# A kernel of attention, experts and sphere convolutions: how z is loaded, and where the projection's operands are kept

**Profiler page.** How to read it: one execution, slowest core, us unless ns; L and a number is a source line. 1 busy time by engine, 2 the same in 40 slices (tenths; PEclk the granted TensorE clock), 3 DMA queues, 4 the chain that set the end, 5 groups by cost and what they waited for, 6 DMA issues and landing times. The chain is left out here.

```text
span 2438.7 us, 36116 instructions
## 1 busy us (share of the span) xinstructions
PE 2147.6 (88%) x13392; PEld 1456.9 (60%) x13392; DVE 1401.5 (57%) x2092; ACT 984.1 (40%) x1813; POOL 1032.1 (42%) x692
## 2 busy tenths in 40 slices
PE   4997699999778999959699989999999957995998
PEld 3787544444664444414377877877877845663676
DVE  6443567775355777614334435435445458995995
ACT  2320045555003555523344535535445425533451
POOL 3420346773014776413122323313323328863983
PEclk9998789999887999979799999999999978997999
DMA  8649501110760111054534244244343247736782
GB/s 323 217 189 232 142 23 40 53 40 19 191 175 29 43 40 40 27 199 160 186 110 158 87 143 143 87 143 140 106 143 111 84 121 219 215 93 160 206 230 68
DMA packets 138252, 313.16 MB, mean 128 GB/s; under 512 B 17162, under 2 KB 28298, under 8 KB 129898
## 3 DMA queue, kind: packets, MB, share of 16 engines
q1 hardware_dynamic: 119914, 277.41, 36.6%
q10 hardware_dynamic: 18176, 33.56, 3.9%
HBM read 226.34 MB, written 71.99 MB: 122 GB/s over the span
## 5 line engine op out<-in xcount | busy, mean ns | idle before, releaser
L878 DVE TENSOR_REDUCE at_nm<-at_ps_a 128x1 f32<-128x512 f32 x512 | 326.1, 678 | 178.6 <-PE at_ps_a L732 178.6
L1280 DVE TENSOR_TENSOR ml_f_low<-ml_f,ml_f_high 128x512 fp32r<-128x512 f32 x128 | 177.3, 1385 | 389.9 <-ACT ml_f_high L1255 389.9
L1329 POOL TENSOR_TENSOR ml_ht_low<-ml_hf,ml_ht_high 128x512 fp32r<-128x512 f32 x128 | 166.1, 1298 | 544.6 <-ACT ml_hf L1252 544.6
L822 ACT ACTIVATE at_pt<-at_ps_c 128x512 f32<-128x512 f32 x512 | 278.0, 595 | 231.3 <-PE at_ps_c L749 231.3
L1251 ACT ACTIVATE ml_ht_high<-ml_ps_h,ml_b1t 128x512 fp32r<-128x512 f32 x128 | 88.2, 689 | 378.0 <-PE ml_ps_h L1190 330.6
L1201 PE MATMUL ml_ps_o<-ml_f_high,ml_ht_high 128*128 128x512 f32 x512 | 201.4, 393 | 21.7 <-DVE ml_f_low L1280 11.9
L1190 PE MATMUL ml_ps_h<-ml_xt_high,ml_f_high 128*128 128x512 f32 x512 | 205.0, 400 | 10.4 <-issue 7.0
L1190 PE MATMUL ml_ps_h<-ml_xt_high,ml_f_low 128*128 128x512 f32 x512 | 201.7, 394 | 0.0
L1190 PE MATMUL ml_ps_h<-ml_xt_low,ml_f_high 128*128 128x512 f32 x512 | 201.6, 394 | 0.0
L1201 PE MATMUL ml_ps_o<-ml_f_high,ml_ht_low 128*128 128x512 f32 x512 | 199.9, 390 | 0.0
L1201 PE MATMUL ml_ps_o<-ml_f_low,ml_ht_high 128*128 128x512 f32 x512 | 199.7, 390 | 0.0
(11 more groups left out here) (225 smaller groups left out, 5332.1 us busy)
## 6 DMA issues: line engine op xcount, KB each, us to landing
ml_f<-in_L_conv_fc_weight SPq DMA_DIRECT2D x64, 1024.0 KB, 4.9
cv_z<-z_scratch SPq DMA_DIRECT2D x104, 384.0 KB, 7.7
z_scratch<-pj_z SPq DMA_DIRECT2D x64, 384.0 KB, 2.4
at_ts<-at_q SPq DMA_DIRECT2D x64, 256.0 KB, 2.4
sa_xw<-x SPq DMA_DIRECT2D x36, 256.0 KB, 4.3
sb_xw<-x SPq DMA_DIRECT2D x36, 256.0 KB, 4.8
pj_x<-in_x SPq DMA_DIRECT2D x8, 1024.0 KB, 12.3
attended<-at_osb SPq DMA_DIRECT2D x32, 256.0 KB, 2.0
```

Source lines behind the costliest of these rows:

```text
L822: nc.scalar.activation(pt[:, t, h], ps_c[:, e % RING], ACT.Exp).then_inc(emptied, 1)
L878: nc.vector.tensor_reduce(nm[:, g % 2, t, h:h + 1], ps_a[:, e % RING], AX_X, ALU.max, negate=True).then_inc(maxed, 1)
L1280: nc.vector.tensor_tensor(f2p[1][:, s % 2], f2[:, s // CH % 2, s % CH], f2p[0][:, s % 2].bitcast(F32), ALU.subtract).then_inc(f2_low, 1)
L1329: nc.gpsimd.tensor_tensor(hT[1][:, s % 2], hf[:, s % 2], hT[0][:, s % 2].bitcast(F32), ALU.subtract).then_inc(h_low, 1)
```

**Timings so far.**

| | us |
|---|---|
| median of 3 runs | 2437.96 |
| lowest and highest | 2436.08, 2443.09 |
| the profiled execution's own time | 2440.51 |
| its span in the trace | 2438.7 |
| TensorE busy (share of the span) | 2147.6 (88%) |
| VectorE busy | 1401.5 (57%) |
| ScalarE busy | 984.1 (40%) |
| GpSimd busy | 1032.1 (42%) |

**Reference program.**

```python
q = _rope(split_heads(_conv(_mcl(x, Wq, bq), q_conv_w, q_conv_b, 3)))
k = _rope(split_heads(_conv(_mcl(x, Wk, bk), k_conv_w, k_conv_b, 3)))
v = split_heads(_conv(_mcl(x, Wv, bv), v_conv_w, v_conv_b, 3))
qk = einsum('bceqd,bcekd->bceqk', q, k) / sqrt(h)
a = softmax(qk, axis=-1)
o = einsum('bceqk,bcekd->bceqd', a, v)
o = ...                                   # heads back to rows: (b, c, h, w)
return _conv(_mcl(o, Wo, bo), o_conv_w, o_conv_b, 0)
```

**Change tried.** z is loaded by two transfers instead of one: q and k (2 KB of each row) by SyncE's queue, v (1 KB) by ScalarE's. TensorE waits for v only before the products of v. In the second batch's attention GpSimd writes each group's result over the k plane of that group in `Q`, not to DRAM; SyncE loads the first batch's planes over q, and Wo, the mixing matrix (now built on the host), the biases and the first two rounds of x over v. The tile `Q` stays allocated through the projection, which reads its operands there.

```diff
-                    src = zd[b, :, bass.ds(w0, CW_IN)].rearrange("c w j f -> w c (j f)")
-                    sp.dma_start(Zc[:, p, u].rearrange("p j f -> p (j f)"), src).then_inc(z_in[p], 16)
+                    src = zd[b, :, bass.ds(w0, CW_IN)]
+                    sp.dma_start(Zc[:, p, u, 0:2].rearrange("p j f -> p (j f)"), src[:, :, 0:2].rearrange("c w j f -> w c (j f)")).then_inc(z_in[p], 16)
...
+        @block.scalar
+        def _(act):
+            def load_v(i, p):
+                act.wait_ge(done[p], i + 1)
+                for u in range(CW_PER):
+                    w0 = (i * SL + p) * CW_W + u * CW_OUT
+                    src = zd[b, :, bass.ds(w0, CW_IN)]
+                    act.dma_start(Zc[:, p, u, 2], src[:, :, 2].rearrange("c w f -> w c f")).then_inc(v_in[p], 16)
+
+            with act.Fori(0, NI) as i:
+                for p in range(SL):
+                    load_v(i, p)
+            for p in range(REST):
+                load_v(NI, p)
...
                 for j in range(3):
+                    if j == 2:
+                        pe.wait_ge(v_in[p], (i + 1) * 16 * CW_PER)
...
+    kept_in = b == B - 1
+    planes_in, mix_in = g_.sem("planes_in"), g_.sem("mix_in")
...
-                store(g)
-            for k in range(2):
-                sp.wait_ge(o_out[k], NG // 2 * 16)
+                if not kept_in:
+                    store(g)
+            if kept_in:
+                sp.wait_ge(roped, NG - 1)
+                for c in range(C):
+                    dst = Q[:, 0].rearrange("p (h c) w -> p h c w", h=FH)[:, :, c, 0:W]
+                    sp.dma_start(dst, ad[0, c].rearrange("(h p) w -> p h w", p=P)).then_inc(planes_in, 16)
+                sp.wait_ge(filled, turn["values", NG - 2] + 1)
+                for dst, src in ahead_of_mix:
+                    sp.dma_start(dst, src).then_inc(mix_in, 16)
+                sp.wait_ge(planes_in, 16 * C)
+                sp.wait_ge(mix_in, 16 * len(ahead_of_mix))
+            else:
+                for k in range(2):
+                    sp.wait_ge(o_out[k], NG // 2 * 16)
...
+                dst = plane(1, g) if kept_in else osb[:, g % 2]
+                nc.gpsimd.tensor_tensor(dst, osb[:, g % 2], rsb[:, g % 2], ALU.mult).then_inc(divided, 1)
...
-                if g >= 2:
+                if g >= 2 and kept_in:
+                    act.wait_ge(divided, g - 1)
+                elif g >= 2:
                     act.wait_ge(o_out[g % 2], g // 2 * 16)
...
+class MixTiles:
+    def __init__(self, Q, x, io, tab):
+        flat = Q[:, 2].rearrange("p a w -> p (a w)")
+        at = np.cumsum([0, NQ * C * FH * RQ, 2 * 2 * RQ * CQ, NQ * 2, 2, B * GROUPS, 2 * 2 * W]).tolist()
+        wt, wk, bias, cb, own, r = (flat[:, lo:hi] for lo, hi in zip(at, at[1:]))
+        self.wt = wt.rearrange("p (q c k f) -> p q c k f", q=NQ, c=C, k=FH)
+        self.wk, self.cb, self.own = wk, cb, own
+        self.bias = bias.rearrange("p (q k) -> p q k", k=2)
+        self.r = r.rearrange("p (n k w) -> p n k w", n=2, k=2)
+        self.loads = [(wt, io["L0_conv_Wo"]), (wk, io["mix_taps"]), (bias, io["L0_conv_bo"]), (cb, io["L0_conv_o_conv_b"]), (own, tab["half_group"])]
+        for n in range(2):
+            for half in range(2):
+                self.loads.append((self.r[:, n, half], mix_rows(x, n, half)))
+def mix_rows(a, n, half):
+    q = n % NQ
+    return a[n // NQ, half * CQ:(half + 1) * CQ, q * RQ:(q + 1) * RQ, :].rearrange("c r w -> r c w")
...
+    wt, bias, cb, own, r = tiles.wt, tiles.bias, tiles.cb, tiles.own, tiles.r
...
-            def load_weights(q):
-                sp.dma_start(wt[:, q].rearrange("p c k f -> p (c k f)"), wo[:, q].rearrange("p c k f -> p (c k f)")).then_inc(w_in, 16)
-
-            def load_residual(n):
-                if n >= 2:
-                    sp.wait_ge(summed, 2 * (n - 1))
+            for n in range(2, NN):
+                sp.wait_ge(summed, 2 * (n - 1))
                 for half in range(2):
-                    sp.dma_start(r[:, n % 2, half], rows(x, n, half)).then_inc(r_in[n % 2], 16)
-
-            def load_values(b, half):
-                for c in range(half * CQ, (half + 1) * CQ):
-                    sp.dma_start(O[:, b, c], ad[b, c].rearrange("(h p) w -> p h w", p=P)).then_inc(o_in[b][half], 16)
-
-            load_weights(0)
-            load_values(0, 0)
-            sp.dma_start(bias[:, :, :].rearrange("p q k -> p (q k)"), bo).then_inc(c_in, 16)
-            for k in range(2):
-                sp.dma_start(wr[:, k], ocw[k * CQ:(k + 1) * CQ].unsqueeze(1).broadcast_to([CQ, RQ, C])).then_inc(c_in, 16)
-                sp.dma_start(cb[:, k:k + 1], ocb[k * CQ:(k + 1) * CQ].unsqueeze(0).broadcast_to([RQ, CQ, 1])).then_inc(c_in, 16)
-            sp.dma_start(same[:, :], tab["same_rows"]).then_inc(c_in, 16)
-            sp.dma_start(own[:, :], tab["half_group"]).then_inc(c_in, 16)
-            load_values(0, 1)
-            load_residual(0)
-            for q in range(1, NQ):
-                load_weights(q)
-                if q == 1:
-                    load_residual(1)
-            for half in range(2):
-                load_values(1, half)
-            for n in range(2, NN):
-                load_residual(n)
+                    sp.dma_start(r[:, n % 2, half], mix_rows(x, n, half)).then_inc(r_in[n % 2], 16)
...
-                if n < NQ:
-                    pe.wait_ge(w_in, 16 if n == 0 else 16 * NQ)
...
-                    if q == 0:
-                        pe.wait_ge(o_in[b][half], 16 * CQ)
...
-                            ins = nc.tensor.matmul(pm[c * RQ:(c + 1) * RQ, n % 2, half], wt[:, q, half * CQ + c, k], O[:, b, half * CQ + c, k],
+                            ins = nc.tensor.matmul(pm[c * RQ:(c + 1) * RQ, n % 2, half], wt[:, q, half * CQ + c, k], Q[:, b, k * C + half * CQ + c, 0:W],
...
-            dve.wait_ge(c_in, 16 * 7)
-            for k in range(2):
-                nc.vector.tensor_tensor(wk[:, k].rearrange("p o f c -> p o (f c)").rearrange("p o (f c) -> p o f c", c=CQ),
-                                        same[:, :].rearrange("p (u f v) -> p u f v", u=1, v=1).broadcast_to([P, 2, RQ, CQ]),
-                                        wr[:, k].rearrange("p (o u c) -> p o u c", o=2, u=1).broadcast_to([P, 2, RQ, CQ]), ALU.mult).then_inc(built, 1)
-            dve.wait_ge(built, 2)
             flat = [a.rearrange("p k o f -> p (k o f)") for a in (wkp[0][:, :, :, :], wkp[1][:, :, :, :])]
-            whole = wk[:, :, :, :, :].rearrange("p k o f c -> p (k o f c)")
+            whole = tiles.wk
...
+            tiles = MixTiles(Q, io["x"], io, tab)
             for b in range(B):
                 with ExitStack() as c2:
                     conv_qkv(nc, c2, b, zd, T, cb, Q)
                 with ExitStack() as c2:
-                    attention(nc, c2, b, Q, rope, ad, eye)
-        t1 = g.stat_tiles("1")
-        with ExitStack() as c2:
-            project_mix(nc, c2, io["x"], ad, io["L0_conv_Wo"], io["L0_conv_bo"], io["L0_conv_o_conv_w"], io["L0_conv_o_conv_b"], x1, tab, t1)
+                    attention(nc, c2, b, Q, rope, ad, eye, tiles.loads)
+            with ExitStack() as c2:
+                project_mix(nc, c2, io["x"], Q, tiles, x1, t1)
...
+    w = _np.asarray(inputs.pop("L0_conv_o_conv_w")).reshape(2, C // 2, 2, C // 2)
+    mix_taps = _np.zeros((C // 2, DH, 2, 2, DH, C // 2), _np.float32)
+    for f in range(DH):
+        mix_taps[:, f, :, :, f, :] = w.transpose(3, 2, 0, 1)
+    inputs["mix_taps"] = mix_taps.reshape(P, 4 * P)
```

More of the change, by code:

```diff
@@ L536, in conv_qkv @@
     NI, REST = divmod(CW_N // CW_PER, SL)
-    z_in = g.sems("z_in", SL)
+    z_in, v_in = g.sems("z_in", SL), g.sems("v_in", SL)
     done, kept = g.sems("done", SL), g.sems("kept", PS)
@@ L603, in _, with attention @@
                 dve.wait_ge(kept[s], 3 * CW_PER * (NI * SL + REST) // PS + 1)
-def attention(nc, ctx, b, Q, rope, ad, eye):
+def attention(nc, ctx, b, Q, rope, ad, eye, ahead_of_mix):
     g_ = Scope(nc, ctx, f"at{b}")
@@ L711, in divide @@
                 pool.wait_ge(o_copied, g + 1)
-                nc.gpsimd.tensor_tensor(osb[:, g % 2], osb[:, g % 2], rsb[:, g % 2], ALU.mult).then_inc(divided, 1)
+                dst = plane(1, g) if kept_in else osb[:, g % 2]
+                nc.gpsimd.tensor_tensor(dst, osb[:, g % 2], rsb[:, g % 2], ALU.mult).then_inc(divided, 1)
             nc.gpsimd.memset(ones_r[:, :].bitcast(F32), 1.0).then_inc(set_up, 1)
@@ L904, in _, with project_mix @@
                     invert((m - PER_G + 1) // PER_G, (m + 1) % PER_G)
-def project_mix(nc, ctx, x, ad, wo, bo, ocw, ocb, x1, tab, t_out):
+RQ = P // WT
+NQ = H // RQ
+CQ = C // 2
+class MixTiles:
[14 more added lines that the diff above has]
+    return a[n // NQ, half * CQ:(half + 1) * CQ, q * RQ:(q + 1) * RQ, :].rearrange("c r w -> r c w")
+def project_mix(nc, ctx, x, Q, tiles, x1, t_out):
     g = Scope(nc, ctx, "pm")
-    RQ = P // WT
-    NQ = H // RQ
-    CQ = C // 2
     NN = B * NQ
[L918 to L924, removed]
```

(25 more changed lines are left out.)

**After the run.** Change in run time: -1.7%.

| | before | changed |
|---|---|---|
| median, us | 2437.18 (4 runs) | 2397.36 (4 runs) |
| lowest and highest | 2436.08, 2443.09 | 2394.27, 2402.40 |
| ratio, 95% interval | | 0.9834 [0.9810, 0.9858] |
| profiled execution's own time | 2440.51 | 2402.40 |
| its span | 2438.7 | 2400.6 |

The account below looks back on a forecast made before the run. The prediction took transfers to set the pace in both places, the convolution's z loads and the gap before projection: 2438 - 19 - 24 = 2395, put at 2397 us as a little gain may stay behind the loads; range 2386 to 2418.

Parts of the forecast that it names:

- Between attention and projection: Second attention's last division to first mix: operands in place beforehand, projection starts about 0.9 us after; 24 us gained.
- steady projection and hidden loads: Projection after its start keeps TensorE's own pace; loads moved into attention find DMA queues nearly idle; no cost expected.
- The loads of z: Convolution: split rows bring a step from 3.24 to TensorE's 2.68 us; 10.6 us first batch, 8 second, 19 together.
- side branch: Convolution's z reads: slow by bytes, not row size, so only the 24 us remain: 2414 us; three chances in ten.
- The way to slower: Convolution's z loads: 202 ns a row whatever its size, 52 steps lose 3.2 us each, near 2580 us; slower 0.03.
- less a little: Convolution: a little of its gain may stay behind the loads, so 2397 us instead of 2395.

**Why the prediction was right in its sum and wrong in one step.**

The forecast said 2397 us, and 2397.36 was measured (2399.81 when the kernel was run again). Two causes make the 39.8 us, and both were forecast. The projection no longer waits for its operands: the first matmul of the mixing stands 10.9 us behind the last division of attention, where it was 36.2. And z is loaded somewhat faster: in the steady part the full DMA engines move 263 GB/s where it was 245, and a step of the convolution takes 2.90 us where it took 3.24. The second gain has the wrong size in the forecast. Its terms:

**Between attention and projection: 24 us expected, 25.5 measured.** The forecast let the projection start 0.9 us after the last division, with its operands in place, and put the first mix 22 to 26 us earlier. It gave no row for the 0.9 us, but the trace before has such a block change of 0.91 us, from the end of the first convolution at 277.23 to attention's first fill at 278.14. The start came after 0.78 us, and the stretch from the division's end to the first mix shrank from 36.2 to 10.9 us. Of these 25.3 us, 11.6 are the earlier start (0.78 us where it was 12.38), 9.4 the waits between the first products and before the mix (1.5 us where they were 10.9), and 4.3 the products themselves (8.6 us where they were 12.9). The second attention and the projection together went from 489.6 to 464.0 us, in the seven other kernels and repeats that had this part they took 463.8 to 466.3, and with the loads of z alone 490.6. The 4.3 us are TensorE's clock. The granted clock around the start of the projection, before and then in the changed kernel (columns: stretch, length, busy us and count of PE, PEld, DVE, ACT, POOL, then granted clock, DMA share, GB/s):

```profile
1059.00:1092.00 33.00, 12.04 (x60) 2.67 (x64) 1.88 (x4) 2.42 (x4) 2.55 (x2) 0.60 0.88 304
```
```profile
1047.00:1062.00 15.00, 13.16 (x92) 5.09 (x96) 2.56 (x5) 4.84 (x8) 4.95 (x3) 0.88 0.01 1
1047.30:1050.60 3.30, 3.30 (x18) 0.88 (x21) 1.14 (x2) 0.00 (x0) 0.17 (x1) 0.52 0.02 5
1050.60:1056.00 5.40, 5.32 (x52) 1.45 (x44) 0.00 (x0) 2.44 (x5) 0.95 (x1) 1.00 0.00 0
```

Before, TensorE stood mostly idle for the loads and was granted 0.60 of full speed, close to the lower of its two levels, 1.2 GHz; the two first passes took 3.2 + 3.3 and 6.4 us. Now it stands idle for 6.2 us, its first 3.3 us of products still run at 0.52, near the lower level, and then, with no wait between them, the rest runs at 1.00, the upper level, 2.4 GHz. Both passes together take 8.62 us (64 matmuls); in the other kernels with this part they took 8.5 to 9.9 us. The forecast took the 12.9 us of the slow level as its bound.

**That steady projection and hidden loads cost nothing: right.** Wo, the planes and x land in attention's time, where the DMA engines were 1 to 6% busy in the 30 us ahead of these loads, and the attention blocks don't grow (346.1 and 343.7 us against 346.1 and 346.3). From the first mix to its end the projection takes 110 us in both kernels.

**The loads of z: 19 us expected, 12 measured. Here a step failed.** It was that a packet of the kernel's first 40 us costs 77 ns, so a 2 KB and a 1 KB row should cost about 150 ns together, from which the pace was to fall to TensorE's 2.68 us a step. The price was taken from transfers of another pattern. In the changed kernel a pair of rows costs 187 ns (263 GB/s over 16 engines), against 201 for one row of 3 KB, and the pace fell only from 3.24 to 2.90 us. In the kernel before with the new loads alone a pair cost 175 ns, which was just enough for 2.68. So splitting the rows over two queues makes these reads only 7 to 13% cheaper by the byte (58 to 62 ns a KB, against 67). What makes them slow is mostly the layout. With the scratch laid out so that the same 128 rows are one run in DRAM, rows of 3 KB on one queue cost at most 147 ns, the pace was 2.68 and the kernel took 2402.5 us, 19 less than with the same loads from the old layout; with every row moved to a multiple of 4 KB it stayed at 3.15 and 3.08. Whether the small gain comes from the smaller rows or from the second queue is not settled: whole rows on two queues ran at 3.24 and 2.94 us a step, split rows on one queue at 3.00 and 2.98, bound by SyncE's issues at 2.95. The forecast's side branch, that slow reading is a matter of bytes and the loads bring nothing, was nearer to the price of these reads, but the loads did bring 12 us; that the layout of the scratch sets the price stood in neither branch.

**How the sum came out right:** 24 + 19 less a little gave 41; the blocks gave 25.5 + 12.0 = 37.5. The other blocks gave 0.6 more in the traces (38.1 in all), and the rest, to 39.8, is the difference between the traced executions and the medians. With the loads 7 us short, the agreement to half a microsecond is luck of that scatter.

**How sure the shares are.** By blocks the change is 25.5 us of projection part and 12.0 of loads. By whole times the projection part alone gave 16.3 us (2421.5 against 2437.8) and the loads alone 21.5 (2416.3 against 2437.9), together 37.8, near the 39.8 of both. The total is firm, the division is known to some 10 us only: by blocks the projection part is the larger, by whole times the loads are. In each view both parts are needed. One cause of the difference is seen: the loads alone ran at 2.68 us a step and took 19.4 us off their blocks, while in the changed kernel, in two traces and in a third with the scratch moved, they ran at 2.78 to 3.00. The two kernels have the same code for these loads and differ in where buffers lie. The place of the scratch in DRAM was moved once and isn't it; the place of the buffers on chip wasn't tried. The loads alone were also run on another chip than the repeat of the changed kernel. The kernel before took 2437.9 us on the one and 2439.8 on the other, which speaks against the chip as the cause but doesn't exclude it.

**The way to slower,** each row costing 202 ns whatever its size, didn't come: a 2 KB and a 1 KB row cost 187 ns together.

**What to carry to other kernels.**

A gap between two stages in which everything waits for loads is best closed by finding a dead buffer for the next stage's operands: here a gap of 36 us fell to 11, and with no waits for loads between its products TensorE was back at its upper clock after 3.3 us, where it had stayed near the lower level. Don't price a transfer by another transfer's rate: look at the rate of the same reads, and if they fill the DMA engines well below what other transfers reach, change their layout before their row size; with the eight channels inside a column of the scratch, one queue and whole rows reached 2.68 us a step, what split rows on two queues reached at best, though the stage that writes the scratch became 8 us longer. When a step has four transfers, count the issue time of the engine that starts them.

**What the runs showed of the hardware that was not expected.**

- Reads of the same 128 rows of 3 KB from DRAM ran at 245 GB/s as eight runs 1.6 MB apart, with the 16 engines full, and at 286 to 296 GB/s, with the engines 86 to 88% busy, as one run of 384 KB. Stores of such rows, alone on the engines from 150 to 185 us of the kernel before, reached 345 to 372 GB/s in single slices of 0.9 us.
- Two issues of this transfer by SyncE take 1.29 us, and with the gaps four need 2.95 us: a limit that hid behind the DMA engines until there were four a step.
- The same loads ran at 2.68 us a step in one kernel (281 GB/s from 230 to 250 us) and at 2.78 to 3.00 in another (263 GB/s), in two traces of it and one with its scratch moved. No run explains it.
- After 6.2 us without matmuls TensorE was granted 0.52 of full speed for its first 3.3 us of products and then 1.00. Before, when its first products came in bursts of 3.2, 3.3 and 6.4 us with waits of 6.9 and 4.1 us between them, it was granted 0.58, 0.58 and 0.56 in them.
